# The adaLN modulation moved into the transformer's program, selects that wait for themselves, and another order of the experts' first loads

### What is the reference?

```python
# x: (16, 512, 128) f32; L = 4 layers, D = 128, H = 16 heads of HD = 8, F = 512
x = L0_attn_x
mod = (_silu(L0_c) @ L0_wmod).reshape(L0_c.shape[0], 6, 1, -1)
sa, ca, ga, sb, cb, gb = (mod[:, 0], mod[:, 1], mod[:, 2], mod[:, 3], mod[:, 4], mod[:, 5])
ga = (2 * (ga >= 0) - 1) * jnp.maximum(jnp.abs(ga), 0.25)
gb = (2 * (gb >= 0) - 1) * jnp.maximum(jnp.abs(gb), 0.25)
h = _layernorm(x, axis=-1) * (1 + ca) + sa
x = x + ga * transformer(h)
h = _layernorm(x, axis=-1) * (1 + cb) + sb
x = x + gb * experts(h)

def transformer(x):            # four layers, then a LayerNorm
    for i in range(L):
        xn = layer_norm(x, ln1_w[i], ln1_b[i])
        x = x + mha(xn, mask, in_proj_w[i], in_proj_b[i], out_proj_w[i], out_proj_b[i])   # mask: causal + ALiBi
        xn = layer_norm(x, ln2_w[i], ln2_b[i])
        x = x + (jax.nn.gelu(xn @ ffn1_w[i].T + ffn1_b[i], approximate=False) @ ffn2_w[i].T + ffn2_b[i])
    return layer_norm(x, final_w, final_b)

def experts(x):                # 8 experts (128 -> 256 -> 128), the best 2 of each row weighted
    raw_gate = jax.nn.softmax(jnp.einsum('btd,de->bte', x, gate), axis=-1)
    topk_scores, topk_idx = jax.lax.top_k(raw_gate, TOP_K)
    mask = jax.nn.one_hot(topk_idx, E, dtype=raw_gate.dtype).sum(axis=-2)
    gate_topk = mask * raw_gate
    gate_topk = gate_topk / jnp.maximum(gate_topk.sum(axis=-1, keepdims=True), 1e-12)
    h = jax.nn.relu(jnp.einsum('btd,edh->beth', x, W1) + b1[None, :, None, :])
    expert_out = jnp.einsum('beth,ehd->betd', h, W2) + b2[None, :, None, :]
    return jnp.einsum('bte,betd->btd', gate_topk, expert_out)
```

### What was edited?

`modulation_program` is emptied. Its work is done at the head of the transformer program: each of the 16 batches has a place of its own in SBUF, laid over the buffers for exponentials (`PT`), so all x loads can be in flight and the batch is worked on in place. ScalarE takes the normalisation (scale and bias), VectorE keeps the statistics and the product with the scale row and makes the bias, GpSimd keeps the power and the addition of the shift row. SyncE loads the first four batches, the identities and, after the store of the modulation, the twelve constants that come from DRAM, before it loads the modulation rows and the other batches; the six loads of causal rows follow. The memsets of VectorE and the causal rows of GpSimd now stand ahead of the modulation in their engines' streams. The first step of SyncE's table is issued after the store of batch 0, and the other 15 stores follow it. The first exponential waits for all stores of the batches. In the pipeline the add on `words` is gone and the select follows the wait directly. In the experts program the first batch's rows are loaded first, then four small constants with a semaphore of their own, and then the expert weights, for which TensorE and ScalarE wait only after the first router.

```diff
--- before.py
+++ after.py
@@ -127,6 +127,14 @@
     return (n - SHIFT[head, i]) * len(WORK) + POSITION[head, i, part]
 
 
+PARTS = ((0, 2), (2, 4), (4, 8), (8, 16))
+
+
+def part_of(b):
+
+    return next(i for i, (first, end) in enumerate(PARTS) if first <= b < end)
+
+
 WQK = 2 * D + 4
 WV = 2 * D
 WOF = 2 * D + 4 * D + 4 * D + D + 6
@@ -137,6 +145,7 @@
     NSTEP = NB * L
     xs, wqk_d, wv_d, wof_d, qc_d, kc_d, id_d, idb_d = (io[k] for k in ("xs", "wqk", "wv", "wof", "qc", "kc", "ident", "identb"))
     scr = [io["scr0"], io["scr1"]]
+    NM = 6 * D
     with ExitStack() as ctx:
         def sb(name, shape, dt=F32):
             return ctx.enter_context(nc.sbuf_tensor(name, shape, dt))
@@ -176,7 +185,6 @@
         nhalf = sb("nhalf", [P, TB])
         bqk_s = sb("bqk_s", [P, 1])
         qscale = sb("qscale", [P, 1])
-        word = sb("words", [1, 17])
         qk32 = sb("qk32", [P, 2, T])
         qk_r = sb("qk_rest", [P, 2, T])
         parts = sb("parts", [P, 2, 3, T], BF16)
@@ -194,6 +202,24 @@
         xnT2 = sb("xnT2", [P, T])
         hT = sb("hT", [P, 4, T])
         xo = two("xo", [P, TB, D])
+        cT = sb("cT", [P, NB])
+        scT = sb("scT", [P, NB])
+        rows = sb("mod_rows", [P, NB, 2 * D])
+        st0 = sb("st0", [P, TB, 6])
+        mv0 = sb("mv0", [P, NB, TB, 2])
+        rs0 = sb("rs0", [P, NB, TB])
+        nb0 = sb("nb0", [P, NB, TB])
+
+        def flat(tile):
+            return tile[:, :, :, :].rearrange("p u a t -> p (u a t)")
+
+        held = [flat(PT[0])[:, i * TB * D:(i + 1) * TB * D] for i in range(8)] + [flat(PT[1])[:, i * TB * D:(i + 1) * TB * D] for i in range(6)] \
+            + [flat(PT[2])[:, i * TB * D:(i + 1) * TB * D] for i in range(2)]
+        h0 = [v.rearrange("p (t d) -> p t d", d=D) for v in held[0:NB]]
+        wmod = flat(PT[2])[:, 2 * TB * D:2 * TB * D + NM]
+        mod = flat(PT[3])[0:NB, 0:NM].rearrange("b (c d) -> b c d", d=D)
+        gate_abs = flat(PT[2])[0:NB, 2 * TB * D + NM:2 * TB * D + NM + 2 * D].rearrange("b (i d) -> b i d", d=D)
+        gate_sign = flat(PT[3])[0:NB, NM:NM + 2 * D].rearrange("b (i d) -> b i d", d=D)
         ident = sb("ident", [P, P])
         identb = sb("identb", [P, P], BF16)
 
@@ -220,6 +246,9 @@
         scoresT_ready, exp_done, masked, pv_done = sem("scoresT_ready"), sem("exp_done"), sem("masked"), sem("pv_done")
         oraw_done = sems("oraw_done")
         xb_done, x1b_done = sem("xb_done"), sem("x1b_done")
+        c_in, silu_done, mod_ready, mod_done, mod_out = (sem(n) for n in ("c_in", "silu_done", "mod_ready", "mod_done", "mod_out"))
+        x0_in, rows_in, h_out = sems("x0_in", 4), sems("rows_in", 4), sems("h_out", NB)
+        var0, pow0, nb0_done, xh0_done, scaled0, h0_done = (sem(n) for n in ("var0", "pow0", "nb0_done", "xh0_done", "scaled0", "h0_done"))
         vp_init, consts_init, causal_init = sem("vp_init"), sem("consts_init"), sem("causal_init")
 
         def need(eng, s, count):
@@ -249,12 +278,21 @@
                     return
                 index -= WORK_BANKS
 
-        def run(table, one):
+        def run(table, one, after_first=None):
 
             for it in range(FIRST, NSTEP + AFTER):
                 for head, i, off in table:
                     if 0 <= it + off < NSTEP:
                         one(head, i, it + off)
+                if after_first and it == FIRST:
+                    after_first()
+
+        def stream_in(eng, n):
+
+            if n < NB:
+                eng.wait_ge(h_out[n], 16)
+            else:
+                landed(eng, x_out, n - NB)
 
         def causal_rows(side, count):
             return causal_T[:, side, :, :].rearrange("r b t -> r (b t)").unsqueeze(1).to_broadcast([CAUSAL_ROWS, count, T])
@@ -263,24 +301,51 @@
 
         @block.sync
         def _(sp):
-            sp.wait_ge(consts_init, 1)
-            sp.wait_ge(causal_init, 1)
-            sp.dma_start(q_rows[2:2 + CAUSAL_ROWS, :, :], causal_rows(0, PAIRS // 2)).then_inc(const_in, 16)
-            sp.dma_start(later_rows[:, :, :], causal_rows(1, PAIRS // 2)).then_inc(const_in, 16)
+            def load(i):
+                for b in range(*PARTS[i]):
+                    if b < NB:
+                        sp.dma_start(h0[b], io["x"][b].rearrange("(t p) d -> p t d", p=P)).then_inc(x0_in[i], 16)
+
+            def load_rows(i):
+                part = slice(PARTS[i][0], min(PARTS[i][1], NB))
+                sp.dma_start(rows[:, part, :], io["mod"][part, 0:2 * D].partition_broadcast(P)).then_inc(rows_in[i], 16)
+
+            def modulate(b):
+                sp.wait_ge(h0_done, b + 1)
+                sp.dma_start(xs[b].rearrange("p (t d) -> p t d", d=D), h0[b]).then_inc(h_out[b], 16)
+
+            sp.dma_start(cT[:, :], io["cT"]).then_inc(c_in, 16)
+            sp.dma_start(wmod, io["wmod"]).then_inc(c_in, 16)
+            for i in range(2):
+                load(i)
+            sp.dma_start(ident[:, :], id_d).then_inc(const_in, 16)
+            sp.dma_start(identb[:, :], idb_d).then_inc(const_in, 16)
+            sp.wait_ge(mod_done, 1)
+            sp.dma_start(io["mod"], mod.rearrange("b c d -> b (c d)")).then_inc(mod_out, 16)
             for e in range(2):
                 top = HALF * e
                 for p in range(2):
                     sp.dma_start(QS[p][top + M_ROW:top + ALIBI_END, :, :], qc_d[2:5].rearrange("r (m e) t -> e r m t", e=2)[e]).then_inc(const_in, 16)
                     sp.dma_start(KS[p][top + M_ROW:top + ALIBI_END, :, :], kc_d[2:5].rearrange("r (m e) t -> e r m t", e=2)[e]).then_inc(const_in, 16)
                     sp.dma_start(KS[p][top + ALIBI_END:top + EXP_ROWS, :, :], kc_d[0:2].rearrange("r (m e) t -> e r m t", e=2)[e]).then_inc(const_in, 16)
-                    sp.dma_start(KS[p][top + EXP_ROWS:top + HALF, :, :], causal_rows(2, PAIRS)).then_inc(const_in, 16)
-            sp.dma_start(ident[:, :], id_d).then_inc(const_in, 16)
-            sp.dma_start(identb[:, :], idb_d).then_inc(const_in, 16)
+            sp.wait_ge(mod_out, 16)
+            for i in range(len(PARTS)):
+                if i >= 2:
+                    load(i)
+                load_rows(i)
+            sp.wait_ge(consts_init, 1)
+            sp.wait_ge(causal_init, 1)
+            sp.dma_start(q_rows[2:2 + CAUSAL_ROWS, :, :], causal_rows(0, PAIRS // 2)).then_inc(const_in, 16)
+            sp.dma_start(later_rows[:, :, :], causal_rows(1, PAIRS // 2)).then_inc(const_in, 16)
+            for e in range(2):
+                for p in range(2):
+                    sp.dma_start(KS[p][HALF * e + EXP_ROWS:HALF * (e + 1), :, :], causal_rows(2, PAIRS)).then_inc(const_in, 16)
+            modulate(0)
 
             def one(head, i, n):
                 p = n % 2
                 if head == "xln":
-                    landed(sp, x_out, n - NB)
+                    stream_in(sp, n)
                     need(sp, xh1_done, n - 1)
                     sp.dma_start(x_ln[p][:, :, :], xs[n].rearrange("p (b d) -> p b d", d=D)).then_inc(x_ln_in[p], 16)
                 elif head == "wqk":
@@ -331,12 +396,20 @@
                         need(sp, read["f2_", b], n + 1)
                     sp.dma_start(xs[n + NB].rearrange("p (b d) -> p b d", d=D), xo[p][:, :, :]).then_inc(x_out[p], 16)
 
-            run(SP_ORDER, one)
+            def modulate_rest():
+                for b in range(1, NB):
+                    modulate(b)
+
+            run(SP_ORDER, one, modulate_rest)
             for n in (NSTEP - 2, NSTEP - 1):
                 landed(sp, x_out, n)
 
         @block.tensor
         def _(pe):
+            pe.wait_ge(silu_done, 1)
+            for i in range(2):
+                last = nc.tensor.matmul(W[i][0:NB, 0:NM // 2], scT[:, :], wmod[:, i * NM // 2:(i + 1) * NM // 2], start=True, stop=True)
+            last.then_inc(mod_ready, 1)
             pe.wait_ge(const_in, 16 * 20)
             pe.wait_ge(vp_init, 2)
 
@@ -455,10 +528,23 @@
 
         @block.scalar
         def _(act):
+            act.wait_ge(c_in, 32)
+            nc.scalar.activation(scT[:, :], cT[:, :], ACT.Silu).then_inc(silu_done, 1)
+
+            def modulate(b):
+                act.wait_ge(nb0_done, b + 1)
+                for t in range(TB):
+                    last = nc.scalar.activation(h0[b][:, t, :], h0[b][:, t, :], ACT.Identity, bias=nb0[:, b, t:t + 1], scale=rs0[:, b, t:t + 1])
+                last.then_inc(xh0_done, 1)
+
             def exps(t, e, n):
                 r, j, vs = EXP_TILES[t]
                 width, bank = T - j * P, EB[(2 * t + e) % EXP_BANKS]
                 need(act, pv_done, 16 * n + 4 * r + j + 1 - 8)
+                if n == 0 and t == 0 and e == 0:
+                    for b in range(NB):
+                        act.wait_ge(h_out[b], 16)
+                    act.wait_ge(mod_out, 16)
                 need(act, scoresT_ready, NEXP * n + 2 * t + e + 1)
                 if len(vs) == 1:
                     to, scores = PT[j][:, r % 2, 2 * vs[0] + e, :], bank[:, 0:width]
@@ -536,6 +624,37 @@
```

(79 more changed lines are left out.)

132 lines of the change are left out of this document (removed).

### What does the profiler show before the change?

One profiled execution on the slowest core, in us unless ns is written; L12 is line 12 of the kernel. 1 busy time (PEld: TensorE's weight loads), 2 busy tenths in 40 slices (PEclk: granted clock), 3 DMA queues, 4 the chain that ended last, 5 costly groups with the idle time before them and its releaser, 6 DMA issues. The chain is left out here.

```text
span 3206.5 us, 91933 instructions
## 1 busy us (share of the span) xinstructions
PE 2960.0 (92%) x30724; PEld 1670.5 (52%) x30724; DVE 2605.8 (81%) x7224; ACT 2394.1 (75%) x4721; POOL 1697.6 (53%) x3124
## 2 busy tenths in 40 slices
PE   0279999999999999999999999999999976999999
PEld 0134555555555555555555555555555544777776
DVE  6288888888888888888888888888888824777775
ACT  0158999999999899999999999998998862333333
POOL 4346666666666666666666666666666430101010
PEclk9999999999999999999999999999999997999999
DMA  4334444444444444444444444444444412101010
GB/s 137 86 82 112 128 121 119 120 122 118 118 125 121 130 124 119 120 123 120 117 117 126 129 128 120 120 121 120 119 118 119 106 46 61 40 26 39 26 39 11
DMA packets 292905, 328.32 MB, mean 102 GB/s; under 512 B 52138, under 2 KB 248810, under 8 KB 292474
## 3 DMA queue, kind: packets, MB, share of 16 engines
q1 hardware_dynamic: 292474, 322.84, 36.7%
HBM read 219.41 MB, written 75.55 MB: 92 GB/s over the span
## 5 line engine op out<-in xcount | busy, mean ns | idle before, releaser
L467 ACT ACTIVATE probsT<-scoresT 128x512 f32<-128x512 f32 (+2 forms) x3072 | 1464.5, 528 | 211.8 <-PE scoresT L359 170.7
L557 DVE TENSOR_REDUCE nmax_before<-work 128x1 f32<-128x384 f32 (+2 forms) x1792 | 1007.0, 608 | 88.2 <-PE work L392 78.4
L375 PE MATMUL pv<-probsT,v_padded 128*32 128x512 f32 (+3 forms) x8192 | 726.5, 444 | 0.2
L557 DVE TENSOR_REDUCE nmax<-work 128x4 f32<-128x512 f32 x1024 | 661.8, 685 | 39.0 <-PE work L392 34.0
L647 POOL TENSOR_SCALAR_AFFINE_SELECT probsT<-probsT 128x512 f32<-128x512 f32 x1024 | 643.5, 628 | 0.0
L392 PE MATMUL work<-k_stack,q_stack 64*128 64x128 bf16 (+3 forms) x7168 | 527.9, 244 | 46.0 <-DMA k_stack<-parts_dram 14.8
L392 PEld LDWEIGHTS work<-k_stack,q_stack 64*128 64x128 bf16 (+1 forms) x7168 | 250.2, 95 | 539.6 <-issue 237.7
L645 POOL TENSOR_TENSOR words<-words 1x1 f32<-1x1 f32 x1024 | 188.9, 185 | 503.8 <-ACT probsT L467 496.8
L355 PE MATMUL scoresT<-q_stack,k_stack 64*128 64x128 bf16 x4096 | 395.5, 221 | 10.9 <-ACT probsT L467 10.6
L359 PE MATMUL scoresT<-q_stack,k_stack 53*128 53x384 bf16 (+2 forms) x3072 | 399.8, 271 | 0.0
L447 PE MATMUL work<-w_of,hT 128*128 128x128 f32 x2048 | 295.4, 287 | 9.5 <-DVE nmax_before L557 7.3
(11 more groups left out here) (134 smaller groups left out, 3909.0 us busy)
## 6 DMA issues: line engine op xcount, KB each, us to landing
parts_dram<-parts SPq DMA_DIRECT2D x128, 384.0 KB, 3.3
w_of<-wof_dram SPq DMA_DIRECT2D x64, 707.0 KB, 4.4
q_stack<-parts_dram SPq DMA_DIRECT2D x256, 96.0 KB
k_stack<-parts_dram SPq DMA_DIRECT2D x256, 96.0 KB
x_ln<-residual_stream SPq DMA_DIRECT2D x64, 256.0 KB, 5.4
q_stack<-parts_dram SPq DMA_DIRECT2D x256, 64.0 KB
k_stack<-parts_dram SPq DMA_DIRECT2D x256, 64.0 KB
x_res<-residual_stream SPq DMA_DIRECT2D x64, 256.0 KB, 2.8
```

What stands on the lines that cost most here:

```text
L375: last = nc.tensor.matmul(PV[32 * a:32 * a + 32, j * P:T], Vp[p][:, j, 4 * r + a, :], PT[j][:, r % 2, a, :], start=(s in (0, 12)), stop=(s ...
L467: nc.scalar.activation(to, scores, ACT.Exp).then_inc(exp_done, 1)
L557: nc.vector.tensor_reduce(to, work_bank("M", t, n, e)[:, 0:count * width].rearrange("p (m c) -> p m c", m=count), AX.X, ALU.max, negate=Tr ...
```

### How long did it take before?

| what | us |
| --- | --- |
| median of 3 runs (3208.05 to 3212.68) | 3210.16 |
| the profiled execution's own time | 3208.24 |
| span of the profiled execution | 3206.5 |
| TensorE matmul, busy over the span | 2960.0 (92%) |
| VectorE, busy over the span | 2605.8 (81%) |
| ScalarE, busy over the span | 2394.1 (75%) |
| GpSimd, busy over the span | 1697.6 (53%) |
| stretch 240 to 2550 us: TensorE, VectorE, ScalarE, GpSimd busy, of 2310 | 2280.99, 2048.51, 2086.28, 1501.19 |
| last instruction of the modulation program on GpSimd ends | 77.02 |
| GpSimd builds the causal rows, from and to | 79.60 to 91.68 |
| first matmul of the transformer program | 117.66 |
| last VectorE instruction of the transformer program ends | 2655.81 |
| first matmul of the experts program | 2684.50 |

### What was predicted before the run?

The prediction took TensorE to bound the 64 middle steps, busy 2281 of 2310 us, so only the serial ends could gain: 3210 - 45 (head) - 9 (tail) = 3156 us, range 3142 to 3174.

### What happened to the run time?

New time over old: 0.9844, so faster.

The changed kernel takes 3160.2 us (median of 4 runs, 3156.04 to 3160.95) against 3209.11 us before (4 runs, 3207.06 to 3212.68): a ratio of 0.9844, 95% interval 0.9827 to 0.9861, 49 us faster. The span of its profiled execution is 3159.2 us, 47.3 us shorter than the 3206.5 before.

What follows compares the result with a forecast made beforehand.

Steps and rivals of the forecast that it cites:

- the head: Serial stretch before the 64 steps: set-up overlaps loads and modulation, so the pipeline's first statistics start 45 us earlier than 111.36.
- the tail: Start of the experts: first rows and four small constants load ahead of the weights, first statistics after some 5 us, saving 9.
- the middle: The 64 steps, where TensorE is busy 2281 of 2310 us: no gain expected, 0.3% allowed either way.
- twelve constants stand ahead of the rows, which land near 23 us: Start of the modulation: twelve constant loads, about 0.75 us of issue each, precede the first modulation rows, landing near 23 us.
- 2.8 us a batch, by GpSimd's power and addition: Modulation pace: an estimated 2.8 us a batch against GpSimd's power and addition, with normalisation on ScalarE; fifteen more end near 66.5.
- no gain from them: Adds on `words` in the 64 steps: removing them gains nothing, since they are GpSimd's, busy 1501 us, and TensorE 2281 of 2310.
- The strongest rival, a select that holds VectorE back while it waits (3398 us): In the middle, a select waiting for its exponentials holds VectorE, adding up to 242 us; small chance, 0.04 for slower overall.

### Why was the prediction right?

Measured were 3160.2 us, with a ratio of 0.9844 [0.9827, 0.9861] to the kernel before (3209.11 us), and 3157.1 us when the changed kernel ran again. Predicted were 3156 us, from 45 us at the head, 9 at the tail and nothing in the middle. The main cause is the head: **the pipeline's first statistics start at 66.56 us instead of 111.36, for the most part because the transformer's set-up now runs beside the modulation instead of behind it.** With the set-up alone put back behind the modulation, inside the same program, 30.2 us lay again between the end of the modulation and the first statistics, which started at 89.62 us, and the kernel took 3180.65 us.

- **The head, 45 us predicted, 44.8 measured.** Before, the set-up stood between the end of the modulation and the pipeline, and its last load was issued here:

```profile
107.48 0.43 SPq L278 DMA_DIRECT2D identb<-identb_dram  x1
```

  The 44.8 us split by the two traces. Before, from the end of the last batch's addition (77.02 us) to the pipeline's first statistics it took 34.3 us: 2.5 to the next program, 12.1 for GpSimd's causal rows, 16.2 to issue 20 loads of constants, and 3.5 for the pipeline's own first loads behind them. After the change the statistics start 1.4 us before that addition ends (67.98). That is 35.8 us, and the run with the set-up put back accounts for 31.6 of them (30.2 behind the end of the modulation against 1.4 ahead of it); the other 4.2 are the change of program and two loads that stayed early there. The other 9.0 us are the modulation, which ends at 67.98 instead of 77.02: 11.7 us from its pace (from the first to the last product with the scale row, 53.3 us before and 41.6 after), less 2.6 us since the first such product starts later (24.26 against 21.70). That the sum of 45 us was met this closely is in part luck: the first product started about 1 us later than predicted, and the pipeline's first statistics did not follow the last batch but stood 1.4 us ahead of its end.
- **The step "twelve constants stand ahead of the rows, which land near 23 us".** It was right to about 1 us: the first product starts at 24.26 us after 8.38 us of waiting for the rows. With the constants moved behind the rows and the loads of x the wait was 0.53 us, the first statistics came at 58.77 us, and the kernel took 3149.5 us where the changed one took 3157.1 on the same chip. So the change itself leaves 7.6 us at this place.
- **The step "2.8 us a batch, by GpSimd's power and addition".** The trace shows 2.80 us and GpSimd almost without a gap for most of the batches, 1.46 for the power and 1.26 for the addition, and 2.77 us as the mean of all fifteen. The number is right, but partly by luck: in the trace before, GpSimd's power took 1.0 to 1.1 us and its addition 1.26, which is about 2.3 us; VectorE's share (1.5 for the statistics, 0.15 for the bias, 0.69 for the product) is about 2.3 as well, and no row gave the other 0.5. What filled most of it is a power that takes 1.46 us beside VectorE's product. With the normalisation back on VectorE a batch took 3.27 us and the first statistics started 7.0 us later, which is what the move of that work to ScalarE is worth; 10 to 15 us had been expected of that run. The other 4.7 of the 11.7 us of pace were not tried.
- **The tail, 9 us predicted, 7.2 to 7.9 measured.** The mechanism was right and the size was off. The prediction gave the seven issues and one landing some 5 us; the trace shows 6.83 from the first DMA to the first statistics: 3.3 us of issue and then 3.6 us until the last small constant, `rank`, has landed, which is what ends the wait. With the experts' weights alone put back ahead of the first batch's rows it was 14.02 us again, and the stretch from the transformer's last add to the end was 550.0 us against 543.1.
- **The middle, 0 predicted, 5.4 us longer measured.** The prediction put nothing there and allowed 0.3% either way, which covers it. By the starts of GpSimd's power in each of the 64 steps it is 3.1 us in the first four steps, 3.3 from there to step 63, and 1.0 less behind that. The 3.1 us the prediction missed. They stand between steps 3 and 4 (38.80 us against 35.96). 1.28 of them are the load of the exponential's table, which used to run in the shadow of the wait for the first scores and now runs behind that wait. The rest goes with a TensorE that works at its slow rate for longer. This is the same value product of eight 128x384 matmuls, 78 us from the power of step 0 before the change, 80 us after it, and 80 us with the set-up put back behind the modulation:

```profile
191.30 0.85 PE L375 MATMUL pv<-probsT,v_padded 128*32 128x384 f32 x8
```

```profile
148.30 1.51 PE L448 MATMUL pv<-probsT,v_padded 128*32 128x384 f32 x8
```

```profile
171.27 0.85 PE L445 MATMUL pv<-probsT,v_padded 128*32 128x384 f32 x8
```

  With the set-up put back, where the product is fast again, steps 3 to 4 took 37.28 us, 1.3 more than before, which the table load alone accounts for. In the other six traces with the modulation inside the product took 1.51 us and these steps 38.8 to 39.4. Why the rate rises later was not tried. The 3.3 us from step 4 on are no effect of the change that shows: eight traces gave 2246 to 2254 us for that part, with the changed kernel at both 2247.7 and 2251.3.
- **The one-element adds on `words` ahead of the selects: "no gain from them", and none was measured.** With the adds alone put back the ratio was 0.9845 [0.9827, 0.9863], against 0.9844 [0.9827, 0.9861] without; these intervals would not show a difference of a few us. The adds did cost something that a profile shows: the weight loads of the value products waited 46.3 us for selects with the adds, 51.0 in the kernel before, and 2.6 without. But a weight load runs ahead of its matmul, and TensorE's own idle time there was 0.2 us either way. The stretch is TensorE's, as one line of windows shows for the changed kernel (start:end, length, then busy us of TensorE, its weight loads, VectorE, ScalarE, GpSimd; then granted clock, DMA share, GB/s):

```profile
195.00:2505.00 2310.00, 2277.96 (x26227) 1216.70 (x26225) 2036.43 (x5244) 2081.19 (x4165) 1368.64 (x1863) 1.00 0.45 121
```

- **The strongest rival, a select that holds VectorE back while it waits (3398 us), is refuted.** The selects now carry 612.3 us of waiting, and VectorE is busy 2036 us of 2310 in this stretch, against 2049 before. Its idle time before the reductions of maxima is 92.4 and 48.4 us, against 88.2 and 39.0: a few us more, and not the hundreds that the rival needs.

Taken together the prediction named the right cause and came within about 4 us. The tail was oversized by 1 to 2 us, 3 us were missed where the pipeline fills, and the head was exact partly because small errors cancelled.

### What carries over to other kernels?

A stretch in which the bounding engine has nothing to do is worth its full length: look first for set-up that no data forces to stand behind anything, and lay it beside the work that has to come first. Then read the issuing queue in that stretch line by line, since the order of small loads sets when the first real work starts: here twelve constants that are needed 50 us later held the first product back by 8 us. A wait that vanishes from an engine's list, even 40 us of it, gives nothing if that engine runs ahead of the one that sets the pace.

### What did the runs show of the hardware that was not expected?

**VectorE and GpSimd stretch each other's small instructions.** In the changed kernel's modulation the 128x4 `TENSOR_SCALAR` on `mv` takes 0.83 us when it starts during GpSimd's addition and ends with it (40.89 + 0.83 = 41.72, 40.44 + 1.26 = 41.70); where the addition has ended or is about to, it takes 0.17. GpSimd's power takes 1.46 us when it starts beside VectorE's product (41.71 to 42.39), and 1.01 to 1.09, in this kernel and the one before, where no product runs; with the normalisation back on VectorE, where the two no longer overlap, its median in the modulation is 1.04. The Trainium skill says in GPSIMD Engine Reference, section Specifications, that GpSimd's SBUF interfaces are shared with VectorE, with contention when the DVE instruction is in a 2-port performance mode or has two SBUF inputs. The traces agree for the product, which has two inputs in SBUF; which mode the `TENSOR_SCALAR` ran in no trace here shows.

**A table load can leave the shadow of a wait.** It took 1283 ns in every row of it. The Trainium skill, ScalarE: Activation LUTs, section What ACT_TABLE_LOAD costs, states about 1283 ns and a drain of about 1380 ns behind it. The first figure agrees. At the first exponential of the changed kernel the load starts at 138.00 and the exponential at 139.30, so no further 1.4 us show behind it there, and in the median of the trace's 128 loads 0.01 us lie between a load and the next activation. For what a load costs here the measurement decides: about 1.3 us.

**The granted clock in a window is not always what the matmuls ran at.** The same kernel, twice, in windows (start:end, length, busy us of TensorE, its weight loads, VectorE, ScalarE, GpSimd; granted clock, DMA share, GB/s); the first execution, then the second:

```profile
100.00:140.00 40.00, 22.20 (x163) 10.33 (x165) 34.16 (x74) 5.29 (x8) 7.51 (x9) 0.50 0.37 97
```

```profile
100.00:140.00 40.00, 22.26 (x165) 10.37 (x165) 34.16 (x74) 5.35 (x8) 7.26 (x9) 1.00 0.36 97
```

The row says 0.50 (the 1.2 GHz level) in one and 1.00 (2.4 GHz) in the other, and TensorE's busy time is the same. The second trace has no clock event before 151.8 us, so its 1.00 is no reading. Just behind it the first value product, eight matmuls of 128x512, takes these times, again in the first and in the second execution:

```profile
144.71 1.93 PE L448 MATMUL pv<-probsT,v_padded 128*32 128x512 f32 x8
```

```profile
144.64 1.94 PE L448 MATMUL pv<-probsT,v_padded 128*32 128x512 f32 x8
164.05 1.06 PE L448 MATMUL pv<-probsT,v_padded 128*32 128x512 f32 x8
```

1.93 and 1.94 us, against 1.06 some 19 us later. Both ran at the slow rate there, whatever the row says; the kernel before has 1.00 in such rows too, and no clock event before 190.6 us. The Trainium skill, TensorE: Matmul & The Clock Gate, section Seeing it yourself, warns that the clock events in a profile have been seen to be unreliable on trn2, and the two executions agree with that. For the rate here the durations of equal matmuls are the better witness.
